# The second feed-forward's first pass laid into the attention rounds, and the attention's preparation chain placed later in each round

**Profile.** How to read it: one execution, slowest core, us unless ns; L and a number is a source line. 1 busy time by engine, 2 the same in 40 slices (tenths; PEclk the granted TensorE clock), 3 DMA queues, 4 the chain that set the end, 5 groups by cost and what they waited for, 6 DMA issues and landing times.

```text
span 731.2 us, 16686 instructions
## 1 busy us (share of the span) xinstructions
PE 588.9 (81%) x6220; PEld 392.9 (54%) x6220; DVE 524.8 (72%) x1414; ACT 388.9 (53%) x691; POOL 275.9 (38%) x384
## 2 busy tenths in 40 slices
PE   1889974456589999999998567988777999999675
PEld 1677762454245455455444466877554555665454
DVE  7998858666657767766623768998898776676695
ACT  4598857321377877786787732221574222221474
POOL 7255565211335245244210322777445121111243
PEclk9999995565699999999999578999899999999999
DMA  8401123002113023113110000000000000000012
GB/s 324 98 2 32 32 89 116 0 1 65 34 35 67 27 42 67 32 37 67 34 35 2 1 1 0 1 0 0 2 0 1 0 1 0 1 0 1 1 43 73
DMA packets 35990, 24.98 MB, mean 34 GB/s; under 512 B 22298, under 2 KB 33116, under 8 KB 35532
## 3 DMA queue, kind: packets, MB, share of 16 engines
q1 hardware_dynamic: 31236, 19.24, 9.8%
q0 software_dynamic: 4032, 4.16, 2.9%
q10 hardware_dynamic: 648, 0.59, 0.3%
HBM read 10.32 MB, written 2.10 MB: 17 GB/s over the span
## 4 chain that ended last, share of the span: by engine, by line
PE 35%; issue 18%; DVE 17%; ACT 13%; POOL 7%; DVEq 5%; POOLq 4%; DMA 1%; ACTq 0%
ACT z L388 4%; PE ps L874 4%; POOL shared L440 4%; PE ps L1116 4%; PE ps L1111 3%; ACT shared L1182 3%; DVEq L351 2%; DVE shared L1796 2%; POOLq L372 2%; PE ps L1102 2%; PE ps L1103 2%; PE ps L853 2%; PE ps L924 2%; DVE st L350 2%; PE ps L687 2%
## 5 line engine op out<-in xcount | busy, mean ns | idle before, releaser
L1258 ACT ACTIVATE shared<-ps 128x1024 f32<-128x1024 f32 x144 | 144.6, 1024 | 50.7 <-PE ps L853 49.9
L369 POOL TENSOR_TENSOR rstd<-arg,minus_half 128x4 f32<-128x4 f32 (+1 forms) x56 | 64.0, 1143 | 229.9 <-DVE arg L357 149.3
L388 ACT ACTIVATE z<-x_tile,shift,rstd 128x128 f32<-128x128 f32 (+1 forms) x192 | 78.4, 483 | 47.8 <-POOL shift L373 43.4
L874 PE MATMUL ps<-shared 128*32 128x512 f32 (+7 forms) x1024 | 79.2, 417 | 6.8 <-DVE shared L1614 6.6
L440 POOL DMA_DIRECT2D shared<-shared x84 | 48.5, 585 | 52.8 <-PE ps L853 46.8
L853 PE MATMUL ps<-shared 36*64 36x448 bf16 (+7 forms) x1024 | 57.4, 289 | 0.0
L526 POOL TENSOR_TENSOR shared<-shared 128x512 f32<-128x512 f32 x32 | 35.5, 1109 | 42.4 <-ACT shared L1173 42.3
L407 PE MATMUL ps<-ident,z 128*128 128x128 f32 x128 | 27.6, 355 | 26.5 <-ACT z L388 25.3
L350 DVE BATCH_NORM_STATS2 st<-x_tile 128x6 f32<-128x128 f32 (+1 forms) x224 | 48.3, 277 | 0.0
L874 PEld LDWEIGHTS ps<-shared 128*32 128x32 f32 x1024 | 25.5, 109 | 41.7 <-issue 32.2
L1182 ACT ACTIVATE shared<-shared 128x128 f32<-128x128 f32 x128 | 44.3, 495 | 0.0
(11 more groups left out here) (194 smaller groups left out, 1405.6 us busy)
## 6 DMA issues: line engine op xcount, KB each, us to landing
shared<-shared SPq DMA_DIRECT2D x96, 48.0 KB
shared<-shared POOLq DMA_DIRECT2D x84, 48.0 KB, 3.4
shared<-in_x_blocks SPq DMA_DIRECT2D x4, 512.0 KB, 6.7
x_tile<-in_x SPq DMA_DIRECT2D x1, 2048.0 KB, 11.1
shared<-shared SPq DMA_DIRECT2D x16, 128.0 KB, 2.6
shared<-in_zeros SPq DMA_DIRECT2D x2, 1024.0 KB, 6.2
out_x<-x_tile SPq DMA_DIRECT2D x8, 256.0 KB, 2.3
late<-in_dft_f SPq DMA_DIRECT2D x1, 768.0 KB, 4.2
```

The lines of the kernel that those rows point to most:

```text
L369: ins = e.tensor_tensor(rstd[q][:, 0:k, :], arg[q][:, 0:k, :], minus_half[:, 0:k * NT].rearrange("p (k i) -> p k i", k=k), ALU.pow)
L388: ins = e.activation(z[q][:, i, :], x_tile[:, tile(seq(stage, b), i)], ACT.Identity, bias=shift[q][:, i:i + 1], scale=rstd[q][:, 0, i:i + 1])
L874: ins = e.matmul(bank(4)[32 * i:32 * i + 32, KB * j:T], v_pair[q][:, j, 4 * g + i, :], pr_, start=(j == 0), stop=(j == 4))
L1258: e.activation(dst, src, ACT.Exp, scale=SCALE).then_inc(s("p_ready"), 1)
```

**Timings so far.**

| what | before |
|---|---|
| time, median of 3 runs | 732.31 us (726.76 to 732.38) |
| profiled execution, its own time | 733.06 us |
| its span in the trace | 731.2 us |
| PE busy | 588.9 us (81%) |
| DVE busy | 524.8 us (72%) |
| ACT busy | 388.9 us (53%) |
| POOL busy | 275.9 us (38%) |
| mean granted TensorE clock | 0.915 |

**Computes.**

```python
x = x + ffn(layernorm(x))        # ffn0
x = x + attention(layernorm(x))  # causal, 16 heads; q and k are unit 6-vectors (exterior products)
x = x + ffn(layernorm(x))        # ffn1

def ffn(x):
    xn = (x - mu) * rsqrt(var + 1e-3) * ln_gamma + ln_beta
    gamma = max(abs(xn))                     # over the whole tensor: 8 x 512 x 128
    xq = clip(xn * 128 / gamma, -128 + 1e-5, 128 - 1e-5)
    return (xq @ w_q) * (gamma * beta / 128) # w_q ternary, beta = mean(abs(weight))

def exterior(p1, p2):                        # attention: six products per head and token
    L = [p1[i] * p2[j] - p1[j] * p2[i] for i < j]
    return L / norm(L)
```

**Patch.** The second feed-forward's first pass gets tiles of its own and runs for sequence b - 2 inside round b: statistics and normalisation on DVE, the power on POOL, the transposes on PE, the scaling on ACT, the maximum on DVE. Only the last two sequences are left for after the rounds. The preparation chain of q and k moves later by about half a round, the same in all rounds: `lines_b`, `guess_len`, `lengths` and `unit_rows` of sequence b + 1 now lie at the start of round b, where `turn_side` had been. In the first round's preparation, `unit_rows(0)` moves into the first feed-forward, and 12 loads of q and k that ACT issued are shared between POOL and ACT. The second feed-forward's outputs go to banks 6 and 7, not 0 and 1. Cut to its core:

```diff
-        xnT = part([B * T])                 # shared with the attention's tiles
-        clipped = [part([T]) for q in range(2)]
+        xnT = part([B * T])                 # now behind v_pair, a place of its own
+        clipped = [part([T]) for q in range(2)]
+        z_f = part([NT, C])                 # and st_f, mv_f, arg_f, rstd_f
...
+        chain = [x for x in ln_stages if x != "ffn1"]
+        link = {x: n for n, x in enumerate(chain)}   # replaces upd in the counts of z_ready, rstd_ready
...
+        def ffn1_stats(e, b):
+            e.drain()
+            if b > 0:
+                e.wait_ge(s("ffn1_rstd"), b)
+            e.wait_ge(s("x_updated"), B * upd["ffn1"] + b + 1 - B)
+            for i in range(NT):
+                e.bn_stats(st_f[:, i, :], x_tile[:, tile(b, i)])
+            e.drain()
+            for i in range(NT):
+                e.bn_aggr(mv_f[:, i, :], st_f[:, i, :])
+            e.drain()
+            fac, add = LN_CONST["ffn"]
+            e.tensor_scalar(arg_f[:, :], mv_f[:, :, 1], fac, add, ALU.mult, ALU.add).then_inc(s("ffn1_var"), 1)
+        def ffn1_rstd(e, b):
+            if b > 0:
+                e.wait_ge(s("ffn1_z"), b)
+            e.wait_ge(s("ffn1_var"), b + 1)
+            e.tensor_tensor(rstd_f[:, :], arg_f[:, :], minus_half[:, 0:NT], ALU.pow).then_inc(s("ffn1_rstd"), 1)
+        def ffn1_norm(e, b):
+            if b > 0:
+                e.wait_ge(s("ffn1_turned"), b)
+            e.wait_ge(s("ffn1_rstd"), b + 1)
+            for i in range(NT):
+                ins = e.tensor_scalar(z_f[:, i, :], x_tile[:, tile(b, i)], mv_f[:, i, 0:1], rstd_f[:, i:i + 1], ALU.subtract, ALU.mult)
+            ins.then_inc(s("ffn1_z"), 1)
+        def ffn1_turn(e, b):
+            e.wait_ge(s("ffn1_z"), b + 1)
+            if b + 3 < B:
+                e.wait_ge(s("coord_copied"), 2 * (b + 3) + 2)
+            else:
+                e.wait_ge(s("k_split"), B)
+                if b > 0:
+                    e.wait_ge(s("ffn1_xn"), b)
+            for i in range(NT):
+                ins = e.transpose(bank(5)[:, P * i:P * i + P], z_f[:, i, :], ident[:, :])
+            ins.then_inc(s("ffn1_turned"), 1)
+        def ffn1_xn(e, b):
+            e.wait_ge(s("ffn1_turned"), b + 1)
+            e.activation(xnT[:, tok(b)], bank(5), ACT.Identity, bias=gam_beta[:, 1:2], scale=gam_beta[:, 0:1]).then_inc(s("ffn1_xn"), 1)
+        def ffn1_amax(e, b):
+            e.wait_ge(s("ffn1_xn"), b + 1)
+            e.tensor_reduce(amax[:, b:b + 1], xnT[:, tok(b)], AX.X, ALU.max, apply_absolute_value=True)
...
 POOL, attention
                     lengths(0, 0)
+                    load_qk(e, 0, 0, "loaded_by_pool", (1,))
+                    load_qk(e, 0, 1, "loaded_by_pool", (1,))
                     ln_rstd(e, stage, 2, 0)
...
-                    lengths(1, 1)
                     def body(b, q):
+                        if inside(b + 1):
+                            lengths(b + 1, 1 - q)
+                        if inside(b + 3):
+                            ln_rstd(e, stage, b + 3, 1 - q)
+                        if inside(b + 2):
+                            add_bias(b + 2, q)
                         if inside(b + 1):
                             if b >= 1:
                                 e.wait_ge(s("scored"), UNITS * b)
-                            load_qk(e, b + 1, 1)
-                        if inside(b + 2):
-                            add_bias(b + 2, q)
-                        if inside(b + 3):
-                            ln_rstd(e, stage, b + 3, 1 - q)
-                        if inside(b + 2):
-                            lengths(b + 2, q)
+                            load_qk(e, b + 1, 1, "loaded_by_pool")
+                        if b >= 1:
+                            ffn1_rstd(e, b - 1)
...
 PE, attention: bias matmuls now behind turn_side(0, 0), turn_side(0, 1), turn_z7(1, 1); the round
-                        turn_side(b + 1) at u = 0, 1; turn_z7(b + 2) at 3; project(b + 2) at 4, 6, 7, 8; weigh(b, 0) at 5, 6
+                        for u in range(UNITS):
+                            scores(b, q, u)
...
+                            if u == 3 and b >= 2:
+                                ffn1_turn(e, b - 2)
+                            if inside(b + 1):
+                                if u == 5:
+                                    turn_side(b + 1, 0)
+                                if u == 6:
+                                    turn_side(b + 1, 1)
+                            if u == 6:
+                                weigh(b, q, 0, 0)
+                            if u == 7:
+                                weigh(b, q, 0, 1)
+                            if inside(b + 2):
+                                if u == 8:
+                                    turn_z7(b + 2, q)
+                                if u == 10:
+                                    project(b + 2, q, 0, (0,))
...
 PE, second feed-forward: its eight turn_z are gone
+                        for v in range(3):
+                            kernel_spectrum(v)
+                        ffn1_turn(e, B - 1)
...
 ACT, attention
                     copy_z(0, 0)
                     ln_norm(e, stage, 1, 1)
                     guess_len(0, 0)
-                    load_qk(e, 0, 0, (1,))
                     copy_z(1, 1)
-                    load_qk(e, 0, 1, (1,))
-                    ln_norm(e, stage, 2, 0)
-                    guess_len(1, 1)
+                    load_qk(e, 0, 1, "loaded", (0,))
...
-                            if u == 14 and inside(b + 2):
-                                guess_len(b + 2, q)
-                            if u == 3 and inside(b + 2):
+                            if b == 0 and u == 0:
+                                ln_norm(e, stage, 2, 0)
+                            if u == 2 and inside(b + 1):
+                                guess_len(b + 1, 1 - q)
+                            if u == 4 and b >= 2:
+                                ffn1_xn(e, b - 2)
+                            if u == 9 and inside(b + 2):
                                 copy_z(b + 2, q)
...
 DVE, first feed-forward: unit_rows(0) at b == 6. DVE, attention: the body in full, new order
+                        if inside(b + 1):
+                            lines_b(b + 1)
+                        if inside(b + 3):
+                            ln_stats(e, stage, b + 3, 1 - q)
                         if b > 0:
                             norm_att(b - 1, 0)
+                            copy_pv(b - 1, 1)
+                        if b >= 2:
+                            ffn1_norm(e, b - 2)
+                        if inside(b + 1):
+                            unit_rows(b + 1)
+                        if b > 0:
+                            norm_att(b - 1, 1)
                         if inside(b + 1):
                             split(b + 1, 0)
                             split(b + 1, 1)
+                        if b >= 2:
+                            ffn1_amax(e, b - 2)
                         if inside(b + 2):
                             copy_coord(b + 2, 0)
+                        if b > 0:
+                            add_att(b - 1)
+                            ffn1_stats(e, b - 1)
                         if inside(b + 2):
                             copy_coord(b + 2, 1)
                         copy_pv(b, 0)
                         if inside(b + 1):
                             copy_v(b + 1, 1 - q)
                         if inside(b + 2):
                             lines_a(b + 2)
...
 DVE, second feed-forward
+                        kernel_copy(0)
+                        ffn1_norm(e, B - 1)
+                        kernel_copy(1)
+                        ffn1_amax(e, B - 1)
```

More of the change, by code:

```diff
@@ L202, in program @@
         zeroed = slice(zeroed, cursor[0])
-        assert max(feed_forward_end, ratio_end) <= zeroed.start
+        assert ratio_end <= zeroed.start
+        xnT = part([B * T])
+        clipped = [part([T]) for q in range(2)]
+        z_f = part([NT, C])
+        st_f = part([NT, 6])
+        mv_f = part([NT, 2])
+        arg_f = part([NT])
+        rstd_f = part([NT])
         w_qk = sb("w_qk", [P, 2, C])
@@ L319, in program @@
         ln_stages = STAGES[1:]
-        turn_stages = [x for x in ln_stages if x != "toep"]
+        chain = [x for x in ln_stages if x != "ffn1"]
+        link = {x: n for n, x in enumerate(chain)}
+        turn_stages = [x for x in chain if x != "toep"]
         upd = {x: n for n, x in enumerate(ln_stages)}
@@ L362, in ln_rstd @@
         def ln_rstd(e, stage, b, q):
-            n = B * upd[stage] + b
+            n = B * link[stage] + b
             k = 2 if stage == "scan" else 1
@@ L376, in ln_norm @@
         def ln_norm(e, stage, b, q):
-            n = B * upd[stage] + b
-            reader, sequence = (ln_stages[upd[stage] - 1], B - 2 + b) if early(b) else (stage, b - 2)
+            n = B * link[stage] + b
```

(89 more changed lines are left out.)

75 lines of the change are left out of this document (26 added, 49 removed).

**After the run.** The kernel now needs 3.2% more time.

The kernel became slower: 754.4 us as a median of 4 runs (750.52 to 756.52) against 731.8 us before (median of 4, one run more than in the table ahead), ratio 1.0319 with a 95% interval from 1.0256 to 1.0381. The profiled execution took 750.52 us, the fastest of the four, with a span of 748.7 us; 17.5 us of span lie between the two traces.

A forecast was written before the change was run, and what follows sets the result against it. The prediction took PE's order to pace the rounds and ACT the chain behind them. From 732.3 us it took 9.5 off behind the rounds and 7.5 before the first exponential, and added 10 inside the rounds: 725 us, between 714 and 736.

The forecast's parts named there:

- Behind the rounds: Last attention output to first clip: one sequence's work left, clip begins near 420 instead of 429.46; 9.5 us off.
- The start: Before the first exponential: first units run while DVE works, chain starts 3 to 4 us earlier; about 7.5 us off.
- The wait at unit 3: Inside the rounds, at `ffn1_turn`: PE stalls for DVE some 2.5 us in rounds 2 to 4, about 1 in 5 and 6.
- With the transposes I take 10 us on: Inside the rounds: stalls at unit 3, partly caught up by ACT, plus four transposes (about 0.7 us a round) add 10 us.
- The stated other side: Unit 3's stall, later `split` and loads feed each other: seven rounds cost 28 us against 17 saved, 743 us; over 1% slower: 0.09.

**Why the prediction was wrong.**

The forecast was 725 us, between 714 and 736, with a chance of 0.09 for slower by over 1%; the kernel took 754.4 us, 22.6 us more than the 731.8 before.

**The main cause.** The attention's preparation chain, moved later so that its second half lies at the head of the round, made the kernel slow. With the feed-forward's pass kept inside the rounds and the chain put back to its old place (some of the pass's instructions shift their slots a little with it), the kernel took 724.8 us against 730.4 before in the same sitting. DVE now begins its round with `lines_b` and the next statistics (5.2 us in a middle round, from 273.02 to 278.23), and what PE needs soon comes behind them: `copy_pv` (the copy of the weighted values), the feed-forward's normalisation, and `unit_rows`, which moreover needs what `lines_b` makes. PE runs in order and waits at its turns, the transposes of these results. Behind these waits the granted clock was at 0.50 for 3.4 to 10.2 us a round, which makes a wait dearer than it is long. With the longest waits filled by useless transposes and nothing else changed, the kernel lost 8.1 us on before (735.9 against 727.7) in place of 22.6; so some 14.5 us of the loss were the clock's by the medians, and 17.8 by the rounds of the two traces.

**In parts,** from the first exponential to the last (209.2 us before, 249.8 after). The moved chain costs 27.6 us without the pass (209.2 to 236.8) and 32.3 with it (217.5 to 249.8). The pass costs 8.3 us with the old chain (209.2 to 217.5) and 13.0 with the moved one (236.8 to 249.8). The clock's share is 17.8 us with the pass (249.8 to 232.0 with filled waits), and 10.8 without it (236.8 to 226.0). The shares overlap and don't add up.

**Behind the rounds: right, and under-sized.** I took 9.5 us off for the pass that no longer stands behind the rounds; it was 11.4 (from the last attention output to the first clip, 21.7 us before and 10.3 after).

**The start: right, and a little under-sized.** I took 7.5 us off before the first exponential; it came 9.5 us earlier.

**The wait at unit 3: seen, and then shrunk.** At its new turn behind unit 3 PE waits for the feed-forward's normalisation. The prediction added up DVE's work from the copy of the values to the feed-forward's normalisation, 11.6 us from 269.00, and PE's arrival near 277. The trace has the end at 280.93 and the arrival at 277.6. These numbers gave a wait of 3.5 us, and the measured one is 3.44. I wrote 2.5, and said that ACT catches up in part. It didn't: ACT sat idle for 3.76 us across the wait, until PE's next scores, and for 2.54 us more while PE was at half clock, waiting for PE both times.

**The step that failed** was "With the transposes I take 10 us on" for the rounds, where the trace shows 39.1 us more from the first exponential to the last attention output. Two terms were missing. The first is the clock: I priced a wait at its length. Rounds 2 to 4 took 33.9 us with idle waits and 30.0 with filled ones, 3.9 us a round, more than the wait of 3.44 us itself. The second is that I looked at one wait only. I took the moved chain as harmless to the rounds without the feed-forward's turn; but round 1, which has no such turn, grew from 26.9 to 31.8 us, and with the pass left out rounds 2 to 4 took 31.1 us against 27.1, for waits of 1.66 us at the transposes of the weighted values and 0.93 us at those of q and k, in a middle round, and the half clock behind them. Moving the turns one to seven units later in PE's order didn't mend it (741.5 us against 727.7 before): PE then waited 1.66 us for `copy_pv`, which DVE started 1.9 us after its input was ready.

**The stated other side** had rounds that grow by 4 us each, and 743 us. The growth was real, 4.6 to 6.9 us in rounds 1 to 7, but its mechanism was only half there: it let the wait at unit 3 feed on later splits and loads, and had neither the clock nor the chain's own waits.

The Trainium skill, in "TensorE: Matmul & The Clock Gate", section "HAM oscillation — how this bites in real kernels", describes a matmul kernel in which a wait for DMA, once a tile, makes the engine start each next tile cold. The traces agree for the wait of 3.44 us for DVE: the clock was 0.54 over the 10 us behind it in round 3, and rounds 2 and 4 have as long a stretch at 0.50. The Trainium skill, in the same page's "Terms", takes the penalty as the throttled time multiplied by the missing share of the clock. From the 10.0 us at a mean of 0.54 that is an estimate of 4.6 us a round; filling the waits gave back 3.9, and the measurement decides.

**What stays open.** With the chain at its old place rounds 2 to 4 took 28.7, 29.7 and 28.0 us, against 27.1 before. 0.6 us a round is the transposes' own time, and 1.1 us more is a longer wait of PE for, most likely, a copy on DVE; no run tests this. Nor did I try the moved chain with `copy_pv` ahead of `lines_b` on DVE, so that the order inside DVE's round is argued from the timelines, while the chain's move as a whole is shown. And why the clock falls behind some waits and not behind others stays open.

**What to carry to other kernels.**

Where PE's order is the pace of a loop, check for every turn in it when its input is ready, on the engine that makes it and in that engine's own order, and not only for the turn that is new. Price a recurring wait on PE by its length plus the stretch at half clock behind it, where the granted clock shows one; a few matmuls without use ahead of the wait tell the two apart in one run. When a change moves work and adds work, try each alone: here the added part alone made the kernel 0.6% faster than before, and with the moved one on top of it it was 3.2% slower than before.

**What the runs showed of the hardware.**

- Four transposes took 0.66 us at full clock and 1.12 us behind the wait. The granted clock of the middle rounds was 0.85 as a mean (33.60 us) in the changed kernel, and 1.00 in the same rounds before.
- A wait of 3.44 us on PE was followed by 10 us at 0.54. Shorter waits also did it, which I had not expected: in the kernel without the pass, and in the one with the turns moved later, a wait of 1.66 us was followed by 6.8 us at 0.50, and the clock of the round (31.20 and 31.40 us) came down to 0.89.
- Filling the idle time with transposes of the identity, 19 in 2.29 us, held the clock at 1.00 though PE was still idle for 1.22 us behind them.
- The length of a wait alone did not tell whether the clock would fall. The kernel before waited 0.96 us once a round in its middle rounds with the clock at 1.00. With the pass inside the rounds and the chain at its old place, PE waited 2.08 us in rounds 2 and 4 at a clock of 1.00, and behind 2.07 us in round 3 it was at 0.50 for 3.4 us.
